# A projection with its second value chunk moved to the end, later transposes in pairs, and a reordered start

## What was changed

The first chunk is values, then come keys and queries, and the second value chunk is last; the transposes of two units follow one another, three and four units behind the matmuls, after every second unit. Behind the last units, inside `project`, VectorE and GpSimd move the scales and split the first queries and the first three key heads of the attention. The buffers for these parts become shared: they lie over the even weight parts, and the odd parts get buffers of their own. At the start, each quarter of the weights is loaded ahead of the same quarter of half of `x`; the other half of `x` follows. Four matmuls over zeros stand ahead of the first products. The key numbers (`key`) are loaded in `attend` instead of `project`, and two buffers of `finish` now lie in `k_raw`.

```diff
+READY = 3
+TURN_BACK = 4
+WARM = 4
@@ project
             for k in range(KC):
-                sp.dma_start(x_raw[:, k, :], xT[:, k, :]).then_inc(x_in[k], 16)
                 sp.dma_start(w_raw[:, 0, k, :], w_all[0][:, k, :]).then_inc(w0_in[k], 16)
+                sp.dma_start(x_raw[:, k, halves[0]], xT[:, k, halves[0]]).then_inc(x_in[k], 16)
+            for k in range(KC):
+                sp.dma_start(x_raw[:, k, halves[1]], xT[:, k, halves[1]]).then_inc(x_in[KC + k], 16)
...
-                v = u.back(2)
+                v = u.back(TURN_BACK)
...
+                if v.static() and v.n() == NU - 2 * TILES + 2:
+                    sp.wait_ge(out_sent[0], 16 * ((NU - 2 * TILES) // 4 + 1))
+                    for b in range(2):
+                        load_fresh(nc, sh, kq_f, b, b)
                 if v.static() and v.n() == NU - TILES + 3:
                     sp.wait_ge(out_sent[0], 16 * ((NU - TILES) // 4 + 1))
                     sp.wait_ge(sh.vf_zero, 1)
                     for b in range(2):
-                        load_fresh(nc, sh, kq_f, b, b)
                         load_fresh_v(nc, sh, v_f.rearrange("(b s) c -> b s c", s=S), b, b)
@@ tensor
+            pe.wait_ge(warm_set, 1)
+            for i in range(WARM):
+                nc.tensor.matmul(TP[0][:, :], warm[:, 0:P], warm[:, :], start=True, stop=True)
...
-                v = u.back(2)
-                if v.within(NU) and kind(v) != "v":
+                if u.slot(2) == 0:
+                    return
+                for v in (u.back(TURN_BACK), u.back(TURN_BACK - 1)):
+                    if not v.within(NU) or kind(v) == "v":
+                        continue
...
                     wait(pe, rp_done, turned(v) + 1)
                     wait(pe, t_evac, v.n(-3))
-                    for h in range(4):
-                        tr = nc.tensor.transpose(TP[v.slot(4)][:, h * P:(h + 1) * P], rp[:, v.slot(4), h * D:(h + 1) * D], ident[:, :])
+                    rows = rp[:, v.slot(4), :]
+                    for r in range(4):
+                        tr = nc.tensor.transpose(TP[v.slot(4)][:, r * P:(r + 1) * P], rows[:, r * P:(r + 1) * P], ident[:, :])
                     tr.then_inc(t_done, 1)
@@ scalar
-                if u.static() and u.n() == 7:
+                if u.static() and u.n() == 5:
                     act.wait_ge(tab, 1)
                     nc.scalar.activation(sin_t, sin_t, ACT.Sin).then_inc(trig, 1)
@@ gpsimd
             run(pool, step, 0)
+            pool.wait_ge(sh.k_in[0], 16 * PLACES)
+            pool.wait_ge(mm_done, NU - TILES)
+            for h in range(READY):
+                nc.gpsimd.tensor_scalar(sh.k_hi[:, h, :]..., sh.k_raw[:, 0, :, h * PSIZE:(h + 1) * PSIZE],
+                                        1.0, 1.0, ALU.mult, ALU.mult).then_inc(sh.khi_done, 1)
@@ vector
-                if u.static() and u.n() == 9:
+                if u.static() and u.n() == 7:
                     rope_tables()
...
+            dve.wait_ge(rs_done, TURNED)
+            move_scales()
+            dve.wait_ge(sh.q_in[0], 16)
+            dve.wait_ge(mm_done, NU - TILES)
+            nc.vector.tensor_copy(sh.q_hi, sh.q_raw[:, 0, 0:QUAD * P]).then_inc(sh.qhi_done, 1)
+            dve.wait_ge(sh.qhi_done, 1)
+            nc.vector.tensor_tensor(sh.q_lo, sh.q_raw[:, 0, 0:QUAD * P], sh.q_hi.bitcast(F32), ALU.subtract).then_inc(sh.qlo_done, 1)
+            for h in range(READY):
+                dve.wait_ge(sh.khi_done, h + 1)
+                nc.vector.tensor_tensor(sh.k_lo[:, h, :]..., sh.k_raw[:, 0, :, h * PSIZE:(h + 1) * PSIZE],
+                                        sh.k_hi[:, h, :]..., ALU.subtract).then_inc(sh.klo_done, 1)
@@ attend
+            sp.dma_start(key[:, :], iota.partition_broadcast(P)).then_inc(sh.key_in, 16)
             for g in range(2):
                 sp.dma_start(sh.wo_raw[:, g, :, :], woT[g].rearrange("r p n -> p r n")).then_inc(sh.wo_in[g], 16)
...
-                if u.static() and u.n() == 1:
-                    move_scales()
...
-                if u.static() and u.n() == 0:
-                    split_q_hi(u, 0)
-                if u.within(UNITS):
+                if u.within(UNITS) and not (u.static() and u.n() < READY):
@@ kernel
-    w_all = np.concatenate([a["L0_cond_Wv"], a["L0_cond_Wk"], a["L0_cond_Wq"]], axis=0)
+    w_v = a["L0_cond_Wv"]
+    w_all = np.concatenate([w_v[:NC_], a["L0_cond_Wk"], a["L0_cond_Wq"], w_v[NC_:]], axis=0)
```

More of the change, by code:

```diff
@@ L35 @@
 QUADS = UNITS // QUAD
+NS = 4
+READY = 3
+TURN_BACK = 4
+WARM = 4
 BLOCKS = KEYS // S
@@ L41 @@
 GATHER_AT = (1, 3, 5, 6)
-ATTN_IN = 16 * (3 + BT)
+ATTN_IN = 16 * (2 + BT)
 FRESH_IN = 16 * QUAD
@@ L134, in __init__ @@
         self.seq_i = sb("seq_i", [P, B], I32)
-        self.key = sb("key", [P, CACHED])
         self.q_rs = sb("q_rs", [P, TILES, HQ])
@@ L142, in __init__ @@
         self.wo_raw = sb("wo_raw", [P, 2, R, HID])
+        self.hi_area = sb("hi_area", [P, NS * KEYS + QUAD * P], F32R)
+        self.lo_area = sb("lo_area", [P, NS * KEYS + QUAD * P], F32R)
+        self.k_hi = self.hi_area[:, 0:NS * KEYS].rearrange("p (n k) -> p n k", n=NS)
+        self.k_lo = self.lo_area[:, 0:NS * KEYS].rearrange("p (n k) -> p n k", n=NS)
+        self.q_hi = self.hi_area[:, NS * KEYS:]
+        self.q_lo = self.lo_area[:, NS * KEYS:]
         self.attn_in, self.rows_done, self.row_set = sem("attn_in"), sem("rows_done"), sem("row_set")
-        self.vf_zero = sem("vf_zero")
+        self.vf_zero, self.key_in = sem("vf_zero"), sem("key_in")
+        self.khi_done, self.klo_done = sem("khi_done"), sem("klo_done")
+        self.qhi_done, self.qlo_done = sem("qhi_done"), sem("qlo_done")
         self.k_in = [sem("k_in0"), sem("k_in1")]
@@ L188, in heads4, with project @@
     return ap.rearrange("p (h d) -> p h d", d=D)
-def project(nc, sh, xT, w_all, seq_tile, seq, inv_freq, sidx, q_w, k_w, pages, page_of_chunk, kT, v_c, iota, ident_d, kq_f, v_f):
+def project(nc, sh, xT, w_all, seq_tile, seq, inv_freq, sidx, q_w, k_w, pages, page_of_chunk, kT, v_c, ident_d, kq_f, v_f):
     s = Scope(nc)
@@ L209, in project @@
         w_raw = sh.wo_raw
-        w_hi = sb("w_hi", [P, 2, KC, NC_], F32R)
-        w_lo = sb("w_lo", [P, 2, KC, NC_], F32R)
+        w_hi, w_lo = ([area[:, 0:KC * NC_].rearrange("p (k n) -> p k n", k=KC), sb(name, [P, KC, NC_], F32R)]
+                      for area, name in ((sh.hi_area, "w_hi_odd"), (sh.lo_area, "w_lo_odd")))
         pos_i = sb("pos_i", [P, TILES], I32)
@@ L233, in project @@
         minus_half = sb("minus_half", [P, 4])
+        warm = sh.v_raw[:, 1, VCH - 1, 0:NC_]
         QP = [s.ps(f"QP{i}", [P, NC_]) for i in range(4)]
         TP = [s.ps(f"TP{i}", [P, NC_]) for i in range(4)]
-        x_in, w0_in = [sem(f"x_in{k}") for k in range(KC)], [sem(f"w0_in{k}") for k in range(KC)]
+        x_in, w0_in = [sem(f"x_in{k}") for k in range(2 * KC)], [sem(f"w0_in{k}") for k in range(KC)]
+        FIRST = TOK // 2
+        halves = [slice(0, FIRST), slice(FIRST, TOK)]
         small_in, ident_in, page_cast = sem("small_in"), sem("ident_in"), sem("page_cast")
@@ L250, in project @@
         const_set, table_step = sem("const_set"), sem("table_step")
+        scale_moved, warm_set = sem("scale_moved"), sem("warm_set")
+        V0 = TILES
         KU = 2 * TILES
         NU = CHUNKS * TILES
+        TURNED = NU - 2 * TILES
         def kind(u):
@@ L258, in kind @@
                 return "q"
-            return "v" if u.n() < KU else "k" if u.n() < 2 * KU else "q"
+            if u.n() < V0 or u.n() >= NU - TILES:
+                return "v"
+            return "k" if u.n() < V0 + KU else "q"
         def turned(u):
-            return u.n(-KU)
+            return u.n(-V0)
         def run(eng, step, lag):
@@ L298, in _ @@
             sp.dma_start(sh.seq_i[:, :], seq.partition_broadcast(P)).then_inc(sh.attn_in, 16)
-            sp.dma_start(sh.key[:, :], iota.partition_broadcast(P)).then_inc(sh.attn_in, 16)
             early_page = [None] * NPP
@@ L307, in early_pages @@
                         sp.wait_ge(sh.attn_in, ATTN_IN)
-                        sp.wait_ge(x_split, KC)
+                        sp.wait_ge(x_split, 2 * KC)
                     else:
@@ L332, in step @@
                 if kind(v) == "v":
-                    chunk = v.n() // TILES
+                    chunk = min(v.n() // TILES, 1)
                     dst = v_f[tile * P:(tile + 1) * P, chunk * NC_:(chunk + 1) * NC_]
@@ L336, in step @@
                 else:
-                    col = (v.base // TILES + (v.j // TILES - 2)) * P
+                    col = (v.base // TILES + (v.j // TILES - 1)) * P
                     dst = kq_f[tile * BT:(tile + 1) * BT, :, bass.ds(col, P)].rearrange("b d c -> d b c")
@@ L345, in step @@
                     for b in range(2):
-                        load_fresh(nc, sh, kq_f, b, b)
                         load_fresh_v(nc, sh, v_f.rearrange("(b s) c -> b s c", s=S), b, b)
-            run(sp, step, 2)
+            run(sp, step, TURN_BACK)
```

(132 more changed lines are left out.)

## The computation

```python
q = einsum('bsd,ed->bse', x, Wq)   # 32 heads of 128
k = einsum('bsd,ed->bse', x, Wk)   # 8 heads of 128
v = einsum('bsd,ed->bse', x, Wv)   # 8 heads of 128
q, k = rope(rmsnorm(q, q_norm_w), pos), rope(rmsnorm(k, k_norm_w), pos)
k_all = concat([k_cache[block_table], k])      # 512 cached keys and 32 fresh ones
v_all = concat([v_cache[block_table], v])
scores = where(valid, q @ k_all.T * SCALE, -1e30)
o = softmax(scores) @ v_all
y = x + o @ Wo.T
out = y + einsum('bct,bcd->bdt', y, weights[condition])
```

## Baseline

| what | value |
|---|---|
| time, median of 3 runs | 1140.31 us (1140.09 to 1141.27) |
| the profiled execution's own time | 1142.14 us |
| its span in the trace | 1140.2 us |
| TensorE (PE) busy | 1099.0 us, 96% |
| VectorE (DVE) busy | 889.4 us, 78% |
| ScalarE (ACT) busy | 726.0 us, 64% |
| GpSimd (POOL) busy | 632.7 us, 55% |

### One profiled run, no edit

How to read it: one execution, slowest core, us unless ns; L and a number is a source line. 1 busy time by engine, 2 the same in 40 slices (tenths; PEclk the granted TensorE clock), 3 DMA queues, 4 the chain that set the end, 5 groups by cost and what they waited for, 6 DMA issues and landing times. The chain is left out here.

```text
span 1140.2 us, 27530 instructions
## 1 busy us (share of the span) xinstructions
PE 1099.0 (96%) x7440; PEld 999.2 (88%) x7440; DVE 889.4 (78%) x2018; ACT 726.0 (64%) x1497; POOL 632.7 (55%) x727
## 2 busy tenths in 40 slices
PE   7989999999959999999999999999999999999998
PEld 5867788888849999999999999999999998888885
DVE  6289998888878888888888888888888885455545
ACT  4344555555538999999999999999999893000000
POOL 0177999888966666666666666666666560000000
PEclk9999999999978999999999999999999999999999
DMA  6555333333265878787878787888788852653521
GB/s 235 210 175 166 121 121 120 118 116 120 81 193 193 301 262 305 262 306 268 297 264 296 257 299 264 293 276 305 261 301 270 285 184 90 175 161 110 158 63 74
DMA packets 197562, 238.20 MB, mean 209 GB/s; under 512 B 18323, under 2 KB 162195, under 8 KB 196116
## 3 DMA queue, kind: packets, MB, share of 16 engines
q1 hardware_dynamic: 177554, 170.51, 45.8%
q0 software_dynamic: 18432, 67.12, 17.0%
q10 hardware_dynamic: 1538, 0.13, 0.1%
HBM read 197.84 MB, written 39.85 MB: 208 GB/s over the span
## 5 line engine op out<-in xcount | busy, mean ns | idle before, releaser
L710 PE MATMUL outT<-pT,v_raw 128*128 128x128 f32 x2048 | 272.3, 276 | 5.6 <-DMA v_raw<-in_v_c,row_now 5.5
L710 PEld LDWEIGHTS outT<-pT,v_raw 128*128 128x128 f32 x2048 | 248.7, 192 | 9.8 <-DMA v_raw<-in_v_c,row_now 9.6
L739 ACT ACTIVATE prob<-score,nbias,q_scale 128x544 f32<-128x544 f32 x256 | 215.8, 843 | 57.2 <-DVE nbias L878 55.0
L865 DVE CUSTOM_DVE_ANT_0 score<-scores,mask 128x544 f32<-128x544 f32 x256 | 184.6, 721 | 69.4 <-PE scores L686 54.4
L773 POOL TENSOR_SCALAR k_hi<-k_raw 128x544 fp32r<-128x544 f32 x256 | 197.7, 781 | 40.5 <-PE scores L686 27.4
L850 DVE TENSOR_TENSOR k_lo<-k_raw,k_hi 128x544 fp32r<-128x544 f32 x256 | 198.6, 776 | 5.3 <-POOL k_hi L773 3.0
L746 ACT ACTIVATE prob<-prob,rtotal 128x512 f32<-128x512 f32 x256 | 181.6, 709 | 0.0
L684 PE MATMUL scores<-k_hi,q_hi 128*128 128x272 f32 x512 | 170.3, 333 | 9.6 <-DVE q_lo L837 4.7
L165 POOL DMA_INDIRECT v_raw<-in_v_c,row_now x128 | 148.7, 1161 | 41.8 <-issue 28.7
L461 POOL TENSOR_TENSOR o_raw<-o_raw,v_raw 128x256 f32<-128x256 f32 x160 | 142.5, 911 | 27.4 <-ACT o_raw L419 26.8
L693 PE MATMUL probsT<-ident,prob 128*128 128x128 f32 x1024 | 154.1, 273 | 0.7 <-ACT pT L729 0.4
(11 more groups left out here) (106 smaller groups left out, 1933.9 us busy)
## 6 DMA issues: line engine op xcount, KB each, us to landing
k_raw<-in_kT SPq DMA_DIRECT2D x512, 128.0 KB
kq_fresh<-o_raw SPq DMA_DIRECT2D x80, 256.0 KB, 2.3
q_raw<-kq_fresh SPq DMA_DIRECT2D x32, 512.0 KB, 4.5
heads_out<-o_out SPq DMA_DIRECT2D x32, 384.0 KB, 3.8
o_raw<-heads_out SPq DMA_DIRECT2D x6, 2048.0 KB, 9.5
wo_raw<-in_w_all SPq DMA_DIRECT2D x11, 1024.0 KB, 5.5
wo_raw<-in_woT SPq DMA_DIRECT2D x8, 1024.0 KB, 11.5
v_fresh_all<-o_raw SPq DMA_DIRECT2D x16, 256.0 KB, 2.3
```

The costliest lines, as they stand in the source:

```text
L710: mm = nc.tensor.matmul(out, v_raw[:, par, c, hd], pT[:, w.slot(2), c * P:(c + 1) * P], start=(head(w) == 0 and c == 0), stop=False, skip_ ...
L739: nc.scalar.activation(prob[:, quad2(u), head(u), :], score[:, u.slot(2), :], ACT.Exp, bias=nbias[:, u.slot(NS):u.slot(NS) + 1], scale=q_s ...
L865: nc.vector.tensor_tensor_reduce(score[:, v.slot(2), :].rearrange("p (a c) -> p a c", a=2), SP_[v.slot(2)][:, :, 0:HALF], mask[:, :].rearr ...
```

## Timing with the edit

Change in run time: +0.29%.

| | before | after |
|---|---|---|
| time, median of 11 runs each | 1139.5 us | 1143.2 us |
| the profiled execution's own time | 1142.14 us | 1143.39 us |
| its span | 1140.2 us | 1141.6 us |
| PE busy | 1099.0 us | 1101.0 us |

The ratio is 1.0029, 95% interval 1.0018 to 1.0040: slower by 3.7 us, where 13 us less was forecast.

What follows compares the result with a forecast made beforehand. The prediction took TensorE to bound the kernel. Seam 6.5, key tiles net 4 and paired turning 2.5 summed to 13 us saved, so 1127.3 us, range 1120 to 1134.

Steps and rivals of the forecast that it cites:

- A chain that starts later than the value tiles leave: Key tiles: GpSimd's chain cannot start as much earlier as the leaving value tiles, with tables and gathers in front, costing 2 us.
- Turning tiles two steps later lets TensorE be about two tiles ahead: Key tiles: later turning gives TensorE a lead against its 8.2 us of waits for rotated tiles, worth 6 us.
- Turning two tiles at a time: Query tiles: turning in pairs removes a switch per pair, an estimated 2 to 3 us.
- The earlier first product: Start of the projection: 7.9 us of waiting before; the gain is mostly swallowed by GpSimd's key chain.
- The seam: Between projection and attention: first exponential about 5 us after the opening instead of 11.3, 6.5 us saved.
- The part behind the opening: Attention's opening to first exponential: key number load, mask, one score reduction and bias remain, about 5 us instead of 11.3.
- the new block to open about as late: Attention's opening: value loads and four stores still stand behind the last product, so it opens 6.5 us after it.
- The strongest way to slower: Key chain: late tables and gathers hold it 20 us more than reckoned, ending near 1147 us; slower given 0.05.

## Afterwards

### Why the prediction was wrong

The main cause of the outcome: the chain that rotates the keys starts 4.7 us late against the work that is left, and what is behind it shifts by that. The change takes eight value tiles (21.8 us) from in front of the keys. These tiles had covered the rotation tables on VectorE and four gathers on GpSimd. Without them the gathers run from 35.8 to 41.3 us although the tables are done at 34.8, and the first rotation comes only 17.1 us sooner; TensorE stands idle for 4.7 us until the first rotated tile is there. With the gathers issued ahead of the wait for the tables, the changed kernel took 1138.45 us instead of 1143.2; with the same gathers pushed in front of the chain, the kernel before took 1147.0 instead of 1139.5. A second cause is as large and kept the forecast gain away, the order of the weight splits: with them two tiles sooner as well, the time fell from 1138.45 to 1133.9 us, and with them alone sooner the changed kernel took 1136.1.

Step by step, as the prediction put it:

- A chain that starts later than the value tiles leave, costing 2 us: right in mechanism, mis-sized. It cost 4.7.
- "Turning tiles two steps later lets TensorE be about two tiles ahead, worth 6 us": this step failed. What TensorE may do next is also set by the split of the next chunk's weights. It stands in VectorE's queue among the key tiles, its last quarter ahead of the seventh tile of eight, so behind the chain of the sixth. That order is the old one; in the kernel before TensorE waited 1.0 us in all for these splits. With the deeper lead it came early to the chunk's end among the keys and to the end of the keys, and then waited, 5.1 us once and 4.8 us once. With these splits two tiles sooner, and the chain started equally early, the last product came 5.3 us sooner and the time fell by 4.6. The prediction read which wait there was (8.2 us for rotated tiles) and not which would stand next in line behind it.
- The clock was left out. After the 5.1 us wait the granted clock was 0.50 for the next 5.2 us, the lower of its two levels (1.2 GHz), and 12 products took that long; after the 4.8 us wait it was 0.51 for 3.3 us. Behind this second stretch TensorE waits for nothing more up to its last product, so it costs 1.6 us: its first tile took 4.34 us where one at full clock takes 2.72. What the stretches of low clock before it cost by themselves is not shown.
- "Turning two tiles at a time", 2 to 3 us: mis-sized, and given without a row that it came from. Two query tiles with their transposes take 6.37 us, where they took 6.40; over 64 query tiles that is 1.1 us.
- The earlier first product, "mostly swallowed": right. It started 1.1 us sooner (6.79 against 7.92 us), behind four products over zeros that ran at the same time as the loads. The first key tile was copied by 34.17 us, and its rotation waited for the gathers until 41.47.
- The seam, forecast 6.5 us shorter: it became 2.7 us shorter. (The prediction's own figures, 11.3 less 5, make 6.3.) The part behind the opening came out nearly as said: 5.8 us from the opening to the first exponential, 5 forecast, 11.3 before; 3.1 of the 5.8 are VectorE's wait for the key numbers, whose load the change had moved there. What failed is "the new block to open about as late": it opened 9.6 us behind the last product's start, not 6.5. Each value copy waits for the store of the tile four before it, so the last one starts 3.6 us behind that product, and eight loads of fresh values (5.2 us of SyncE's queue) stand ahead of the last four stores. With these loads behind the opening, it came 5.7 us after the last product's start and the kernel took 1138.3 us.

How this adds up: the last product came 6.3 us later than before. The first query tile's products start 5.2 us late (101.25 us, where 117.81 before less 21.8 is 96.0) instead of 4 us early. Behind that the clock adds 1.6, and four more tiles to be turned (67 against 63, 0.48 each) add 1.9; turning in pairs takes 1.1 off, and the first query tiles of the kernel before, with 0.8 us of waits for rotated tiles among them, had taken 1.3 us more than its later ones, which is gone. The seam gives 2.7 back, so the first exponential is 3.6 us late, which is the 3.7 us of the time.

The strongest way to slower that the prediction named, late tables and gathers in front of the keys, is one of the two that happened. It was sized at 20 us more than reckoned, where 2.7 us more, together with the gains that did not come, were enough. A small reading does not change this: the gathers of the kernel before ended at 44.35 us, not 44.6.

On the clock the Trainium skill has, in "TensorE: Matmul & The Clock Gate", part 1, that "the default state is throttled, and activity releases the throttle"; the trace agrees, with 0.50 in the 5.2 us after a wait of 5.1 us and 0.99 in the 22.8 us of work after that.

### What to carry to other kernels

Work that is moved away from in front of a chain may have been what hid that chain's preparation; ask what ran under it, on each engine, and when it can now be done. A deeper lead between two engines is worth only as much as the tightest of all the waits between them allows: look through the order of each queue for work that the leading engine needs and that stands behind the slow chain. And a queue that issues transfers can delay a block's end as a computing engine can, so loads that are needed later belong behind the stores that others wait for: eight such loads took 5.2 us of the queue here, and behind the opening they let it come 3.9 us sooner after the last product.

### What the runs showed of the hardware

Issued while VectorE split weights and computed the tables, the four gathers took 1.33, 1.22, 1.50 and 1.50 us of GpSimd, against 1.62, 1.01, 1.00 and 1.00 behind the tables; why was not tried. The slower gathers cost nothing here, since GpSimd then still had 2.61 us to wait for the first key tile.
